# Two graph layers and two expert layers in one kernel: second-layer blocks ordered first, shared units counted in the beat, twelve row places, smaller rings

## The diff under test

The plan lets a gathered C block go ahead of the next A block, and drops the condition on C's gathers. A shared unit S(b) must now go once A block b+3 has started (or C block b has been gathered), and its four steps count against the beat's eight; an undue one only fills what is left after the expert units. `xhl` has 12 places in place of 10. `xs_t` has 3 buffers in place of 4, loaded up to one unit ahead in place of two; `xhl_b` has one buffer in place of two. The zeroing of the scratch rows is cut in 4 parts in place of 3, and one ScalarE copy of C is a slot earlier. The groups stay as they are.

```
-PLACES = 10
+PLACES = 12
+XT = 3
+ZP = 4
...
-    "C": ({"hi_b": 4}, {..., "het_copy": 4, "exp_b": 7}, {"hi_g": 6}, {}),
+    "C": ({"hi_b": 4}, {..., "het_copy": 3, "exp_b": 7}, {"hi_g": 6}, {}),
...
-            ready = [("A", todo_a[0])] if todo_a else []
-            ready += [held[0]] if held and held[0][0] == "C" and given[held[0]] < t else []
+            ready = [held[0]] if held and held[0][0] == "C" and given[held[0]] < t else []
+            ready += [("A", todo_a[0])] if todo_a else []
...
-            if not todo_a or sum(k == "C" for k, _ in held) < 1:
-                gathers("C", 0, todo_c[:2], 2)
+            gathers("C", 0, todo_c[:2], 2)
...
             steps = 0
-            if shared and part0.get(("A", shared[0]), t) + 4 <= t:
+            def due(b):
+                return part0.get(("A", b + 3), t) < t or ("C", b) in given
+            while shared and due(shared[0]):
                 units_in[t].append(("S", shared.pop(0)))
+                steps += SH
             for l, g in ROUTES:
                 while ffn[l, g] and not scatters[l, g] and scattered_at[l, g] < t and steps < STEPS_IN_BEAT:
                     units_in[t].append(ffn[l, g].pop(0))
                     steps += (K0, K1)[l]
...
+            if shared and steps < STEPS_IN_BEAT and part0.get(("A", shared[0]), t) + 4 <= t:
+                units_in[t].append(("S", shared.pop(0)))
...
-        xhl_b = sb("xhl_b", [P, 2, C, 2 * D], F16)
+        xhl_b = sb("xhl_b", [P, C, 2 * D], F16)
-        xs_t = [sb(f"xs_t{k}", [P, 2, UNIT], F16) for k in range(4)]
+        xs_t = [sb(f"xs_t{k}", [P, 2, UNIT], F16) for k in range(XT)]
...
-                        while loaded < sum(... for u in units[:n + 3]):
+                        while loaded < sum(... for u in units[:n + XT - 1]):
...
                 if name == "hi_b":
-                    if b >= 2:
-                        act.wait_ge(tr_b[b % 2], 16 * (b // 2))
-                    copy_out(b, xhl_b[:, b % 2, :, 0:D], xn_b[:], ln_b.xn, ln_b.hi)
+                    if b >= 1:
+                        act.wait_ge(tr_b[(b - 1) % 2], 16 * ((b - 1) // 2 + 1))
+                    copy_out(b, xhl_b[:, :, 0:D], xn_b[:], ln_b.xn, ln_b.hi)
```

More of the change, by code:

```diff
@@ L47 @@
     "A": ({"xt_a": 3}, {"wh_copy": 2, "exp_a": 4}, {"pt_copy": 0, "hi_f": 7}, {}),
-    "C": ({"hi_b": 4}, {"at_copy": 1, "f_copy": 2, "tanh_b": 2, "het_copy": 4, "exp_b": 7}, {"hi_g": 6}, {}),
+    "C": ({"hi_b": 4}, {"at_copy": 1, "f_copy": 2, "tanh_b": 2, "het_copy": 3, "exp_b": 7}, {"hi_g": 6}, {}),
 }
@@ L91, in mk_adj_ffn_kernel @@
     TILES_MAX = max(TILES.values())
-    assert TILES_MAX % 3 == 0
+    assert TILES_MAX % ZP == 0
     EPP = C // K1
@@ L447, in mk_adj_ffn_kernel @@
         gy_read = sem("gy_read")
-        xs_in = sems("xs_in", 4)
+        xs_in = sems("xs_in", XT)
         up, gelu, h_low, down, y_out, y_add = (sem(n) for n in ("up", "gelu", "h_low", "down", "y_out", "y_add"))
@@ L593, in zero_rows @@
             def zero_rows(n):
-                k, part = n // 3, n % 3
+                k, part = n // ZP, n % ZP
                 z = adj_b[:, 0].rearrange("p c d -> p (c d)").bitcast(F16)[:, 0:2 * D]
-                per = TILES_MAX * T // P // 3
+                per = TILES_MAX * T // P // ZP
                 sp.wait_ge(xs_zero, 1)
@@ L605, in slots_in @@
                 r = route_no(layer, g)
-                if n >= 4:
-                    sp.wait_ge(up, LAST[[i for i, u in enumerate(units) if u[0] == "F"][n - 4]] + 1)
+                if n >= XT:
+                    sp.wait_ge(up, LAST[[i for i, u in enumerate(units) if u[0] == "F"][n - XT]] + 1)
                 if m == 0:
                     sp.wait_ge(scattered[r], 16 * 2 * COLS[layer, g])
-                sp.dma_start_transpose(xs_t[n % 4][:], xs_d[r % XS][m * UNIT:(m + 1) * UNIT, :]).then_inc(xs_in[n % 4], 16)
+                sp.dma_start_transpose(xs_t[n % XT][:], xs_d[r % XS][m * UNIT:(m + 1) * UNIT, :]).then_inc(xs_in[n % XT], 16)
             def transposed(dst, src, done):
@@ L623, in _ @@
                         load_x(b + 4)
-                    if b < 3 * XS:
+                    if b < ZP * XS:
                         zero_rows(b)
@@ L632, in _ @@
                         for k in range(XS):
-                            sp.wait_ge(xs_zeroed[k], 16 * 3)
+                            sp.wait_ge(xs_zeroed[k], 16 * ZP)
                     for h in range(gpt):
@@ L649, in _ @@
                     need(sp, b_het, b - 1)
-                    transposed(xt_b[b % 2], xhl_b[:, b % 2], tr_b[b % 2])
+                    transposed(xt_b[b % 2], xhl_b[:], tr_b[b % 2])
                 if name == "tr_g":
@@ L658, in _ @@
                     if k == 0:
-                        while loaded < sum(u[0] == "F" and SCATTERED_BY[u[1:3]] < BEAT_OF[n] for u in units[:n + 3]):
+                        while loaded < sum(u[0] == "F" and SCATTERED_BY[u[1:3]] < BEAT_OF[n] for u in units[:n + XT - 1]):
                             slots_in(loaded)
@@ L710, in scatter @@
                     if r < XS:
-                        pool.wait_ge(xs_zeroed[r], 16 * 3)
+                        pool.wait_ge(xs_zeroed[r], 16 * ZP)
                     else:
@@ L1111, in _ @@
                 if name == "low_b":
-                    low(b, xn_b, xhl_b[:, b % 2], ln_b)
+                    low(b, xn_b, xhl_b[:], ln_b)
                 if name == "mix_1":
@@ L1253, in up_product @@
                 f = KIND_NO[n]
-                xs = xs_t[f % 4]
+                xs = xs_t[f % XT]
                 if k == 0:
@@ L1259, in up_product @@
                             pe.wait_ge(w_lo, (FIRSTS[-1] + 1 + E, PIECES)[layer])
-                    pe.wait_ge(xs_in[f % 4], 16 * (f // 4 + 1))
+                    pe.wait_ge(xs_in[f % XT], 16 * (f // XT + 1))
                     _, experts[n] = nc.values_load_multi_w_load_instructions(
```

## What the kernel has to compute

```
x = x + gat(layernorm(x), adj)        # A: softmax over the 64 neighbours of a graph
x = x + moe0(layernorm(x))            # a shared FFN (512 wide) for every row,
                                      # and the 2 best of 8 private FFNs (512 wide), weighted
x = x + gcn(layernorm(x), adj)        # C: adj @ (x theta) normalised by degree, gate, elu
x = x + moe1(layernorm(x))            # the 2 best of 8 FFNs (256 wide), summed
```

## Baseline

| what | us |
|---|---|
| median of 3 runs (lowest to highest) | 1066.39 (1063.65 to 1068.38) |
| the profiled execution: time / span | 1060.87 / 1059.0 |
| PE busy | 775.0 (73%) |
| DVE busy | 672.1 (63%) |
| POOL busy | 632.1 (60%) |
| ACT busy | 565.0 (53%) |

### Its profile

How to read it: one execution, slowest core, us unless ns; L and a number is a source line. 1 busy time by engine, 2 the same in 40 slices (tenths; PEclk the granted TensorE clock), 3 DMA queues, 4 the chain that set the end, 5 groups by cost and what they waited for, 6 DMA issues and landing times.

```text
span 1059.0 us, 27360 instructions
## 1 busy us (share of the span) xinstructions
PE 775.0 (73%) x9002; PEld 628.3 (59%) x9002; DVE 672.1 (63%) x2131; ACT 565.0 (53%) x1021; POOL 632.1 (60%) x616
## 2 busy tenths in 40 slices
PE   6877669899998987898897887679608968208700
PEld 2435547788787775787776677567607756207500
DVE  3668988797778876876786656857565555204311
ACT  1226556677776765586666566558515755105400
POOL 2010471268711687488833878567877777777775
PEclk9968789999999999899899998889768988659955
DMA  3294246454531343465453545369428588329532
GB/s 102 81 257 133 78 114 143 86 129 111 110 81 43 74 96 86 94 109 109 110 107 66 116 111 111 81 106 187 111 69 165 129 171 176 102 70 166 154 83 69
DMA packets 256884, 119.04 MB, mean 112 GB/s; under 512 B 163396, under 2 KB 247401, under 8 KB 256758
## 3 DMA queue, kind: packets, MB, share of 16 engines
q1 hardware_dynamic: 240374, 83.71, 38.2%
q0 software_dynamic: 16384, 33.59, 11.5%
HBM read 32.30 MB, written 51.38 MB: 79 GB/s over the span
## 4 chain that ended last, share of the span: by engine, by line
POOL 40%; PE 22%; issue 16%; DVE 14%; DMA 5%; ACT 3%; SPq 1%; POOLq 0%; DVEq 0%; ACTq 0%
POOL xs L715 19%; POOL gy L730 17%; PE ps_y L1308 3%; PE ps_h L1269 3%; DVE hlo L1140 3%; PE ps_y L1310 2%; PE ps_y L1309 2%; DMA xs_t<-xs 2%; PE ps_h L1271 2%; PE ps_h L1270 2%; PE ps_h L1181 1%; POOL rs_b L705 1%; DMA xs<-xhl,slot_u 1%; PE ps_h L1180 1%; PE ps_s L1153 1%
## 5 line engine op out<-in xcount | busy, mean ns | idle before, releaser
L730 POOL DMA_INDIRECT gy<-ys,slot_u x256 | 267.2, 1044 | 128.1 <-issue 73.3
L1140 DVE TENSOR_TENSOR hlo<-h,hhi 128x512 f16<-128x512 f32 x304 | 207.9, 689 | 181.5 <-ACT hhi L826 180.5
L715 POOL DMA_INDIRECT xs<-xhl,slot_u x256 | 271.8, 1062 | 75.7 <-issue 75.2
L824 ACT ACTIVATE h<-ps_h 128x512 f32<-128x512 f32 x304 | 182.7, 601 | 243.5 <-PE ps_h L1271 157.7
L826 ACT ACTIVATE hhi<-ps_h 128x512 f16<-128x512 f32 x304 | 182.6, 601 | 0.0
L1308 PE MATMUL ps_y<-w2p_h,hhi 128*128 x640 | 133.2, 226 | 26.0 <-DVE hlo L1140 25.3
L1269 PE MATMUL ps_h<-xs_t,w1p_h 128*128 128x128 f16 x640 | 135.8, 231 | 12.6 <-DMA xs_t<-xs 5.3
L1269 PE MATMUL ps_h<-xs_t,w_h 128*128 128x128 f16 x320 | 74.0, 239 | 83.6 <-DMA xs_t<-xs 71.0
L1270 PE MATMUL ps_h<-xs_t,w1p_h 128*128 128x128 f16 x640 | 133.6, 227 | 0.0
L1309 PE MATMUL ps_y<-w2p_h,hlo 128*128 x640 | 133.4, 226 | 0.0
L1271 PE MATMUL ps_h<-xs_t,w1p_l 128*128 128x128 f16 x640 | 133.3, 227 | 0.0
(11 more groups left out here) (256 smaller groups left out, 2203.3 us busy)
## 6 DMA issues: line engine op xcount, KB each, us to landing
ys<-ysb SPq DMA_DIRECT2D x80, 256.0 KB
xs<-adj_b SPq DMA_DIRECT2D x9, 1024.0 KB, 6.0
X<-in_x SPq DMA_DIRECT2D x16, 256.0 KB, 3.3
xs<-xhl,slot_u POOLq DMA_INDIRECT x256, 2.2
gy<-ys,slot_u POOLq DMA_INDIRECT x256
result<-X SPq DMA_DIRECT2D x16, 256.0 KB
adj_a<-in_adj SPq DMA_DIRECT2D x16, 128.0 KB, 2.3
adj_b<-in_adj SPq DMA_DIRECT2D x32, 64.0 KB
```

The source lines that it names most:

```text
L715: pool.indirect_dma_start(xs_d[r % XS], bass.IndirectOffsetOnAxis(ap=slot_u[:, r, k, j:j + 1], axis=0), xhl_of(layer, START[layer, g] + j ...
L730: pool.indirect_dma_start(gy[:, n % 2, k, c, :], None, ys_d[layer, GROUP_OF[layer][b]], bass.IndirectOffsetOnAxis(ap=slot_u[:, r, k, c0 + ...
L824: act.activation(h32[b % 2][:], ps_h[b % 3][:], ACT.Gelu, scale=1.0 / WSCALE)
L1140: dve.tensor_tensor(hlo[b % 4][:], h32[b % 2][:], hhi[b % 4][:], ALU.subtract).then_inc(h_low, 1)
```

## Timing with the edit

The edit cost 0.94% of the run time.

The changed kernel takes 1074.62 us (median of 20 runs, 1067.54 to 1083.27), against 1064.65 us for the kernel before on the same chips (20 runs): ratio 1.0094, 95% interval 1.0069 to 1.0119. It is slower by about 10 us. The profiled execution took 1067.54 us with a span of 1065.8 us. It is the quickest of the twenty, so its trace shows 7 us of the loss.

The account below looks back on a forecast made before the run. TensorE bounds the beats while A blocks start, GpSimd's row moves the later ones. Three extra beats cost 60 us, shorter early beats give back about 35: 25 us more, taken as 22, so 1088 us, range 1053 to 1118 us.

Parts of the forecast that it names:

- the right side: Whole kernel: slower by over 0.5%, chance 0.62; faster by over 0.5% had 0.25, within 0.5% 0.13.
- the plan: Beat order with shared units counted in the eight steps: 25 us more by the sum, taken as 22 us.
- three extra beats at 20 us: Later groups finish two or three beats behind, to the end: three more beats at some 20 us cost 60 us.
- 35 us back from shorter early beats: Beats 8 to 15, one expert unit in place of two: five shrink some 6.5 us, three 1 us.
- 3 us off for deferred units that fill thin beats: Deferred shared units partly fill thin beats, so 22 us more is taken in place of 25 us.
- The reading of the early beats: While A blocks start, TensorE limits; with a unit of 8.3 us gone, VectorE, busy 42 of 50 us, comes next.
- the 6.5 us that five of the beats were to give back: Five early beats without scatters shrink by some 6.5 us only, because VectorE, busy 42 of 50 us, limits next.
- C never goes ahead of A: In the plan, putting C first never acts: all A blocks have started by beat 15, before any C block is ready.
- The shallower `xs_t` ring: Short second-layer units: may add a few us, mostly under GpSimd's moves.
- The other small edits: Edits of the change besides the plan and the xs_t ring: should cost nothing.

## Looking back

### Why the prediction had the side right and the reason wrong

The main cause of the loss is that a unit's transposed rows are given out one unit ahead in place of two. With that one expression put back, and all else of the change kept, the kernel takes 1064.65 us, a ratio of 1.0008 to before (0.9983 to 1.0033), where the full change has 1.0094. With one unit of lead and four buffers it is 1.0116. That the forecast had the right side is luck: the term that made it slower, the plan, measured nothing, and what did make the kernel slower was left out of its sum.

- **The plan was priced at 22 us more. This step failed: it costs nothing that can be measured.** The prediction took three extra beats at 20 us, 35 us back from shorter early beats, and 3 us off for deferred units that fill thin beats. With the lead put back to two units and four buffers, the new plan has a ratio of 0.9984 (0.9961 to 1.0007). In that kernel the early beats gave back 41 us (214.3 to 173.3 us), a little more than forecast. The extra beats were the mis-sized term: there are four (46 to 50), with the later groups three to five beats behind and not two or three, and the middle of the kernel grew by 45 us only (324.0 to 369.3 us), 11 us each in place of 20. The prediction priced an extra beat as if its length were fixed. It is not: 764 matmuls left the early beats and 676 came back in the middle, and with the work spread thinner the middle beats became shorter on average (324.0 / 13 = 24.9 us before, 369.3 / 17 = 21.7 us after).
- **The reading of the early beats held, its size only roughly.** VectorE is the fuller engine there now: it is busy 46.66 of 50 us from 250 to 300 us in the changed kernel, TensorE 44.88. But the 6.5 us that five of the beats were to give back do not follow from the row named for them: a beat of 25.1 us with VectorE busy 42 of 50 us can fall to 21.1 us, by 4.0 us. The eight beats gave back 5 us each on average, so part of the agreement of 41 with 35 us is luck.
- **That C never goes ahead of A held.** The plan comes out the same in every beat with A first.
- **The shallower `xs_t` ring was taken as "a few us", mostly under GpSimd's moves, and not put into the sum. This is the step that missed the loss.** Its shorter lead costs about 10 us, the whole loss. The traces show why it isn't hidden. In the second expert layer a unit is two steps, and SyncE gives out transposes about 5 us apart (814.67, 819.79 and 824.52 us in the changed kernel; with two units of lead 3 to 5 us apart, 814.87, 819.38, 822.14 and 825.28 us). From giving one out to its first matmul takes about as long (5.4 us with the old plan and one unit of lead, 891.78 to 897.16 us). With one unit of lead nothing is left over. SyncE's queue is in order, and stores that wait stand in it ahead of a transpose: two result stores, which wait for gathers, for 5.50 us in that kernel. Then TensorE starves (6.08 us there, 0.65 us at the same place with two units of lead), VectorE behind it, and GpSimd after that. Under the old plan it then waited 6.98 us for the last group's slot numbers. In the changed kernel it waited 6.1 us for gathered rows to be added, so that their buffers come free, and 2.0 us for scratch rows to be read; with only the lead put back both waits were gone. GpSimd sets the end, but it takes its slots and its free buffers from VectorE: the path to the end runs through engines that have slack.
- **The other small edits were taken to cost nothing, and that held as far as was measured:** all of them, the single `xhl_b` buffer too, are in the kernel with the ratio of 0.9984. They were not tried one by one.

What stays open is why counting the shared steps alone, with the old rules for the rest of the plan, costs 2.6% (1093.01 us) while the whole new plan costs nothing. The plan has 51 beats then and the stretch after beat 15 is 72 us longer than before, but whether the deferred shared units or the 12 places win that back wasn't taken apart.

### What to carry to other kernels

Price a ring by its lead, not by its buffers: compare the time from giving a transfer out to its first use (here about 5 us) with the time of the shortest unit that it feeds (here 3 to 5 us), and add the longest thing that can stand ahead of it in an in-order queue (here 5 to 7 us of stores). When work is moved between stretches of a schedule, count the work that moves and who limits each stretch; extra beats in a plan are not time by themselves. And an engine that sets the end can be slowed through any engine that it takes numbers or buffers from, so "hidden under its moves" has to be read from its waits.

### What was not expected of the hardware

Two result stores held SyncE's queue for 7.32 us and 5.50 us in the traces, while a transpose behind them that had nothing to do with them went out only afterwards. And three buffers were enough for two units of lead: the transpose two units ahead goes into the buffer of the unit just finished and has to wait until that has been read, and still the kernel measured 1.0008 of before.
